# First self-attention of a two-layer decoder: score blocks of 64 by 64 computed by kind and merged by predicated copies on the diagonal blocks

## The chip, the core and the metric

The kernel runs on one core of one Trainium2 chip. The metric is the device time of one execution in microseconds (us). TensorE (PE), VectorE (DVE), ScalarE (ACT), GpSimd (POOL) and the DMA queues (SP) run side by side and are tied together by semaphores that the kernel writes out by hand.

## What is computed

A decoder of two layers over 64 sequences of 128 positions and 128 features, in float32. Each layer has a self-attention, a cross-attention and a feed-forward part, each followed by a residual sum and a layer norm. Only the first part is touched by the change, self-attention with relative positions, 16 heads of 8 features:

```python
def _rel_shift(x):
    B, H, S, L = x.shape
    x = jnp.pad(x, ((0, 0), (0, 0), (0, 0), (1, 0)))
    x = x.reshape(B, H, L + 1, S)
    return x[:, :, 1:S + 1, :]
...
r = _sinusoid_rel_pos(S, dk)
term1 = jnp.einsum('bhqd,bhkd->bhqk', Q, K)
term2 = jnp.einsum('bhqd,kd->bhqk', Q, r)
term3 = jnp.einsum('hd,bhkd->bhk', u, K)[:, :, None, :]
term4 = jnp.einsum('hd,kd->hk', v, r)[None, :, None, :]
scores = (term1 + term3 + _rel_shift(term2 + term4)) / jnp.sqrt(jnp.asarray(dk, dtype=x.dtype))
attn = jax.nn.softmax(scores, axis=-1)
out = jnp.einsum('bhqk,bhkd->bqhd', attn, V).reshape(B, S, H * dv)
return out @ Wo + bo
```

The shift makes a score of one of three kinds: at or below the diagonal (key position k at most the query position q) the position term comes from query q itself; at k = q + 1 it is zero; above that (k > q + 1) it comes from the next query's row.

## The kernel before

The program is six sublayers, run one after another: `self_attention_0`, `cross_attention_0`, `butterfly_ffn`, `attentions_1` (which holds two of them) and `experts_ffn_1`. In `self_attention_0` one turn of a loop starts one sequence on its way, and every engine works in the same turn on up to five different sequences (i is the one that enters, a = i - 1 the one whose scores are computed, t = i - 2, z = i - 3 and w = i - 4 those further on). The first 8 turns are written out, the rest is a loop unrolled by four (`PEEL`, `UNROLL`, `rounds`). The order of the work is the order in which each engine's body writes it; there is no planner.

The scores of a sequence are computed in four chunks c of four heads (`NQ`, `HQ`), 512 columns each, one bank of PSUM:

- PE, `scores(a, par, c)`, L301 and L305: two products over the same 512 columns of `kr` (the keys of the four heads, spread to one head per group of rows, and the position table), one with `ql` (queries for the lower kind) into `pS`, one with `qu` (the next query's rows, the kind above) into `pU`. `pS` has two buffers, taken in turn, `pU` one. PE waits on `s_ex` (the exponentials of the chunk two before have been read from `pS`) and, ahead of the second product, on `s_pu` (`pU` has been read). A float32 product is two instructions in the trace.
- DVE, `soften(a, par, c)`: L406 copies `pU` over `pS` where the mask `above` is set, L411 copies the scores of the kind beside the diagonal (`bs`, one number per row and head, spread along the columns) over `pS` where `beside` is set, L416 takes the negative row maximum of each head. Each waits for the one before by a semaphore (`s_pu`, `s_pe`).
- ACT, `probs`, L478: four exponentials, one per head, and `probsT`, L486, which copies the turned probabilities out of PSUM.
- PE, `turn_probs` (L313) turns the probabilities, and `mix` (L324) multiplies them with the values, four heads at once, each into its own 32 output rows.

Around it in the same turn: PE turns the input (L341), forms keys and values (L348, L349) and queries (L360), and the output projection (L367, L374, L391). DVE divides and norms (L424, L428, L145, L457, L462, L105, L115) and builds `ql` (L442 four times, L450). ACT copies keys (L506) and values (L509) and makes `qb` (L532). POOL spreads the keys over `kr`, once per half g (L566), takes products of neighbouring queries and keys (L600), copies `ql` into `qu` (L605), builds the rows of the kind above (L572, L575), and computes the root for the norm (L134, L138). On DVE a turn runs: L424, L428, chunk 0, L145, chunk 1, L442 and L450, chunk 2, L457 to L115, chunk 3. On POOL it runs: L566 of g = 0 (partitions 0 to 63) once ACT's L506 is there, L600 and L605 twice once DVE's L450 is there, L572 and L575 of g = 0 once ACT's L532 is there, L566 of g = 1 (partitions 64 to 127), L572 and L575 of g = 1, L134, L138.

Of the kernel before, what the change touches and what calls it, by code (L numbers as in the profile page):

```python
# [13 lines left out]
S = 128  # L14
# [16 lines left out]
def awaited(value):  # L31

    return not isinstance(value, int) or value > 0


def in_registers(eng, *values):

    for value in values:
        if not isinstance(value, int):
            eng.to_reg(value)  # L40
# [28 lines left out]
def heads(ap, n):  # L69
    return ap.rearrange("p (h k) -> p h k", h=n)  # L70


def spread(ap, n, where):

    ap = ap.unsqueeze(where)
    shape = list(ap.shape)
    shape[where] = n
    return ap.broadcast_to(shape)
# [70 lines left out]
def self_attention_0(nc, sem, n, x_all, ident, A, ahead, rows_in):  # L149
# [7 lines left out]

    NQ = 4
    HQ = H // NQ
    with ExitStack() as ctx:  # L160
        def sb(name, shape, dt):
            return ctx.enter_context(nc.sbuf_tensor(name, shape, dt))
# [12 lines left out]
        above = sb("a_above", [S, S], U32)  # L175
        beside = sb("a_beside", [S, S], U32)
# [3 lines left out]
        kr = [sb(f"a_kr{k}", [128, H * S], F32) for k in range(2)]  # L180
        vp = [sb(f"a_vp{k}", [S, H, 32], F32) for k in range(4)]
        ql = [sb(f"a_ql{k}", [128, 2, S], F32) for k in range(2)]
# [18 lines left out]
        pU = psum("a_pU", [128, 512])  # L201
# [84 lines left out]
        def _(pe):  # L286
# [3 lines left out]
            def scores(a, par, c):  # L290

                g, half = c // 2, c % 2
                if c == 0:
                    pe.wait_ge(s_ql, a + 1)
                    pe.wait_ge(s_qb, 2 * a + 2)
                if half == 0:
                    pe.wait_ge(s_qu, 2 * a + g + 1)
                    pe.wait_ge(s_kr, 2 * a + g + 1)
                if awaited(4 * a + c - 1):
                    pe.wait_ge(s_ex, 4 * a + c - 1)  # L300
                nc.tensor.matmul(pS[c % 2][:], ql[par][:, g, :], kr[par][:, c * 512:(c + 1) * 512],  # L301
                                 start=True, stop=True)
                if awaited(4 * a + c):
                    pe.wait_ge(s_pu, 4 * a + c)
                nc.tensor.matmul(pU[:], qu[par][:, g, :], kr[par][:, c * 512:(c + 1) * 512],  # L305
                                 start=True, stop=True).then_inc(s_su, 1)

            def turn_probs(a, c):
                pe.wait_ge(s_ex, 4 * a + c + 1)
# [85 lines left out]
        @block.vector  # L395
        def _(dve):
            dve.wait_ge(s_w, 16 * NW)
            dve.wait_ge(s_set, 4)

            def soften(a, par, c):  # L400

                s3 = heads(pS[c % 2][:], HQ)
                in_registers(dve, 4 * a + c + 1)
                dve.wait_ge(s_set, 4)
                dve.wait_ge(s_su, 4 * a + c + 1)
                nc.vector.copy_predicated(s3, spread(above[:], HQ, 1), heads(pU[:], HQ)).then_inc(s_pu, 1)  # L406
                in_registers(dve, 4 * a + c + 1, a + 1)
                dve.wait_ge(s_set, 4)
                dve.wait_ge(s_pu, 4 * a + c + 1)
                dve.wait_ge(s_Bc, a + 1)  # L410
                nc.vector.copy_predicated(s3, spread(beside[:], HQ, 1),  # L411
                                          spread(bs[par][:, 4 * c:4 * c + 4], S, 2)).then_inc(s_pe, 1)
                dve.wait_ge(s_pe, 4 * a + c + 1)
                if awaited(4 * a + c - 3):
                    dve.wait_ge(s_ex, 4 * a + c - 3)
                nc.vector.tensor_reduce(nmx[c][:], s3, AX, ALU.max, negate=True).then_inc(s_mx, 1)  # L416

            def body(i, u, on):
                par = u % 2
                a, z, w, q = i - 1, i - 3, i - 4, 1 - par  # L420
                if on(3):
                    dve.wait_ge(s_ot, z + 1)
                    o4 = pO[:].rearrange("p (h e) -> p h e", h=H)
                    nc.vector.reciprocal(rden[:], o4[:, :, DK]).then_inc(s_rd, 1)  # L424
                    dve.wait_ge(s_rd, z + 1)
                    if awaited(z):
                        dve.wait_ge(s_atp, z)
                    nc.vector.tensor_tensor(heads(att[:], H), o4[:, :, 0:DK], spread(rden[:], DK, 2),  # L428
                                            ALU.mult).then_inc(s_at, 1)
                if on(1):  # L430
                    soften(a, q, 0)
                if on(4):
                    norm_apply(nc, dve, norm, w, par, x_all[:, bass.ds(w, 1), :], y2[par][:].unsqueeze(1))
                if on(1):
                    soften(a, q, 1)
                if on(0):

                    dve.wait_ge(s_qp, i + 1)
                    if awaited(i):
                        dve.wait_ge(s_ql, i)  # L440
                    for k in range(4):
                        nc.vector.scalar_tensor_tensor(t1[:, k, :], pQ[:, k * S:(k + 1) * S], ub[:, k:k + 1], turn[:, k, :],  # L442
                                                       ALU.add, ALU.mult).then_inc(s_t, 1)
                    dve.wait_ge(s_t, 4 * i + 4)
                    if awaited(4 * (i - 1)):
                        dve.wait_ge(s_su, 4 * (i - 1))
                    if awaited(2 * (i - 1)):
                        dve.wait_ge(s_pr, 2 * (i - 1))
                    t4 = t1[:].rearrange("p (g m) q -> p g m q", g=2)
                    nc.vector.tensor_tensor(ql[par][:], t4[:, :, 0, :], t4[:, :, 1, :], ALU.add).then_inc(s_ql, 1)  # L450
                if on(1):
                    soften(a, q, 2)
                if on(3):
                    dve.wait_ge(s_wo, z + 1)
                    if awaited(z - 1):
                        dve.wait_ge(s_y2, z - 1)
                    nc.vector.tensor_tensor(y[q][:], pO[:, 128:256], x_all[:, bass.ds(z, 1), :].rearrange("s b d -> s (b d)"),  # L457
                                            ALU.add).then_inc(s_y, 1)
                    dve.wait_ge(s_y, z + 1)
                    if awaited(z - 1):  # L460
                        dve.wait_ge(norm["normed"], z - 1)
                    nc.vector.tensor_tensor(y2[q][:], y[q][:], bo[:], ALU.add).then_inc(s_y2, 1)  # L462
                    dve.wait_ge(s_y2, z + 1)
                    norm_measure(nc, dve, norm, z, q, y2[q][:].unsqueeze(1))
                if on(1):
                    soften(a, q, 3)
            rounds(dve, n, 4, body)

        @block.scalar
        def _(act):  # L470
# [17 lines left out]
            def body(i, u, on):  # L488
# [48 lines left out]
                    probsT(a, 1)  # L537
                if on(0):
                    act.wait_ge(s_B, i + 1)
                    if awaited(4 * (i - 1)):  # L540
                        act.wait_ge(s_pe, 4 * (i - 1))
                    nc.scalar.copy(bs[par][:], pB).then_inc(s_Bc, 1)
                if on(1):
                    probs(a, 3)
# [1599 lines left out]
```

## Time and profile before

| | us |
|---|---|
| median of 3 runs | 3737.54 |
| lowest, highest | 3733.49, 3742.83 |
| the profiled execution | 3745.17 |
| its span, first to last instruction | 3743.4 |
| PE, DVE, ACT, POOL busy in the span | 3187.5, 2748.2, 2184.4, 2033.0 |
| first self-attention in it (PE's first scores to the last turn's L424) | about 31 to 945 |

An engine's busy time is that of its compute instructions alone. The page names an instruction by its line in the kernel. A matmul's end is modelled, so the distance between the starts of two matmuls is the safer number; PE is the matmul, PEld the load of its weights. The idle time ahead of an instruction is put down to what released it.

### The profile page before, as it was taken

Reading aid. Unit: us, or ns where it says so; the run is one execution under the profiler, and the core shown is the slowest. Engines: PE = TensorE matmul, PEld = TensorE weight load, DVE = VectorE, ACT = ScalarE, POOL = GpSimd, SP = SyncE. Lnnn points to the kernel's source line nnn. Section 1 sums busy time; section 2 is a strip of 40 time slices with the busy share of each in tenths; the row PEclk is TensorE's granted clock in tenths of the full one; section 3 lists DMA queues with packets and bytes.
Section 4 is the critical chain, followed back from the end, with each engine's and each line's share of the span. In section 5 each row is a group of like instructions: output and inputs, shape, how many; then the busy total and the mean of one; then the engine's idle time right before and its main releaser. Section 6 shows DMA issues by size and latency. Waiting matters only on the chain. (4 is left out here: it accounts for less than half of the span.)

```text
span 3743.4 us, 76826 instructions
## 1 busy us (share of the span) xinstructions
PE 3187.5 (85%) x22146; PEld 2200.0 (59%) x22146; DVE 2748.2 (73%) x5247; ACT 2184.4 (58%) x6314; POOL 2033.0 (54%) x1984
## 2 busy tenths in 40 slices
PE   6999999999780889999889988898988986489993
PEld 3555555555660567666666666666666662467772
DVE  5888888888678446888887988888877888224544
ACT  4666666666570336777667776676766775133331
POOL 4666666766236115655555655555555555276335
PEclk9999999999895889999999999999999996589996
DMA  1100000003113110000000000000000001133332
GB/s 51 41 5 4 5 5 4 5 4 119 34 38 111 40 34 10 8 11 9 8 11 8 10 9 8 11 8 8 10 8 8 11 8 36 30 101 97 83 88 69
DMA packets 140894, 109.67 MB, mean 29 GB/s; under 512 B 23931, under 2 KB 126779, under 8 KB 140347
## 3 DMA queue, kind: packets, MB, share of 16 engines
q1 hardware_dynamic: 129616, 87.66, 8.1%
q0 software_dynamic: 8192, 16.79, 1.5%
q8 instruction: 174, 2.85, 0.3%
q10 hardware_dynamic: 2795, 1.41, 0.2%
q14 instruction: 117, 0.96, 0.1%
HBM read 51.28 MB, written 33.55 MB: 23 GB/s over the span
## 5 line engine op out<-in xcount | busy, mean ns | idle before, releaser
L1384 ACT ACTIVATE t_th<-t_args 128x2048 f32<-128x2048 f32 (+1 forms) x320 | 594.8, 1861 | 252.8 <-DVE t_args L1476 235.3
L1616 POOL TENSOR_TENSOR s_pn<-s_p,s_rden 128x512 f32<-128x512 f32 x256 | 266.1, 1040 | 749.9 <-DVE s_rden L1503 737.8
L1603 POOL TENSOR_TENSOR t_args<-t_feat,t_txt 128x2048 f32<-128x2048 f32 (+1 forms) x192 | 653.8, 3406 | 15.0 <-ACT t_th L1384 15.0
L1476 DVE TENSOR_TENSOR t_args<-t_feat,t_txt 128x2048 f32<-128x2048 f32 x128 | 464.6, 3629 | 6.8 <-issue 4.9
L478 ACT ACTIVATE a_pe<-a_pS,a_nmx 128x128 f32<-128x128 f32 x1024 | 290.7, 366 | 281.2 <-DVE a_nmx L416 280.8
L1375 ACT ACTIVATE s_p<-s_pS,s_nm 128x128 f32<-128x128 f32 x1024 | 364.8, 382 | 12.5 <-DVE s_nm L1510 12.4
L1287 PE MATMUL t_pR<-t_th,t_wz 128*32 128x512 f32 (+1 forms) x2560 | 340.5, 607 | 29.3 <-ACT t_th L1384 28.4
L566 POOL TENSOR_TENSOR a_kr<-a_kT,a_hmask 64x1024 f32<-64x1024 f32 x128 | 277.6, 2169 | 122.9 <-ACT a_kT L506 117.9
L1237 PEld LDWEIGHTS s_pP_<-s_xT,s_wa 128*128 128x128 f32 x2048 | 253.5, 194 | 134.8 <-issue 131.1
L1237 PE MATMUL s_pP_<-s_xT,s_wa 128*128 128x128 f32 x2048 | 289.1, 285 | 28.5 <-issue 26.8
L301 PE MATMUL a_pS<-a_kr,a_ql 128*128 128x512 f32 x512 | 271.5, 612 | 32.4 <-ACT a_pe L478 26.4
L1250 PE MATMUL s_pS<-s_xT,s_tT 128*128 128x128 f32 x2048 | 275.3, 277 | 8.0 <-issue 8.0
L1250 PEld LDWEIGHTS s_pS<-s_xT,s_tT 128*128 128x128 f32 x2048 | 272.6, 194 | 9.6
L1242 PE MATMUL s_pP_<-s_wv,s_xT 128*128 128x512 f32 x256 | 163.2, 724 | 118.2 <-DVE s_tT L1489 118.2
L305 PE MATMUL a_pU<-a_kr,a_qu 128*128 128x512 f32 x512 | 262.4, 594 | 0.0
L411 DVE COPY_PREDICATED a_pS<-a_beside,a_bs 128x512 f32<-128x512 uint32 x256 | 242.1, 946 | 24.6 <-issue 3.0
L1489 DVE COPY s_tT<-s_pP_ 128x512 f32<-128x512 f32 x256 | 175.2, 684 | 115.8 <-PE s_pP_ L1237 113.8
L1375 ACT ACTIVATION_READ_ACCUMULATOR s_p<-s_pS,s_nm 128x1 f32 x1024 | 226.7, 221 | 0.0
L2002 DVE TENSOR_TENSOR e_h<-e_sg,e_pU 128x344 f32<-128x344 f32 x160 | 81.8, 511 | 166.5 <-PE e_pU L1833 159.9
L1510 DVE TENSOR_REDUCE s_nm<-s_pS 128x4 f32<-128x512 f32 x256 | 171.5, 670 | 41.7 <-PE s_pS L1250 41.7
L406 DVE COPY_PREDICATED a_pS<-a_above,a_pU 128x512 f32<-128x512 uint32 x256 | 177.3, 693 | 33.6 <-PE a_pU L305 31.8
L1883 ACT ACTIVATE e_sg<-e_pG 128x344 f32<-128x344 f32 x160 | 73.1, 457 | 218.9 <-PE e_pG L1829 218.0
(284 smaller groups left out, 7615.2 us busy)
## 6 DMA issues: line engine op xcount, KB each, us to landing
e_rows_in<-a_blank SPq DMA_DIRECT2D x20, 512.0 KB
e_xb<-e_rows_in SPq DMA_DIRECT2D x40, 256.0 KB, 3.3
e_rows_out<-e_yb SPq DMA_DIRECT2D x40, 256.0 KB, 2.4
b_wu<-in_L_ffn_up_weights SPq DMA_DIRECT2D x9, 512.0 KB, 4.1
b_wd<-in_L_ffn_down_weights SPq DMA_DIRECT2D x9, 512.0 KB, 5.2
a_xs<-x_all SPq DMA_DIRECT2D x64, 64.0 KB, 1.8
c_xs<-x_all SPq DMA_DIRECT2D x64, 64.0 KB
f_xs<-x_all SPq DMA_DIRECT2D x16, 256.0 KB, 2.3
```

The lines of the kernel that those rows point to most:

```text
L301: nc.tensor.matmul(pS[c % 2][:], ql[par][:, g, :], kr[par][:, c * 512:(c + 1) * 512], start=True, stop=True)
L305: nc.tensor.matmul(pU[:], qu[par][:, g, :], kr[par][:, c * 512:(c + 1) * 512], start=True, stop=True).then_inc(s_su, 1)
L478: last = nc.scalar.activation(pe_[c][:, j * S:(j + 1) * S], pS[c % 2][:, j * S:(j + 1) * S], ACT.Exp, bias=nmx[c][:, j:j + 1])
L566: nc.gpsimd.tensor_tensor(heads(kr[par][r, g * 1024:(g + 1) * 1024], 8), spread(kT[par][r, :], 8, 1), spread(hmask[r, :], S, 2), ALU.mult) ...
L1237: last = nc.tensor.matmul(pP[:, j * S:(j + 1) * S], wa[:, HQ * c + j, :], xT[q][:], start=True, stop=True)
L1250: last = nc.tensor.matmul(pS[c % 2][:, j * S:(j + 1) * S], tT[c % 2][:, j * S:(j + 1) * S], xT[par][:], start=False, stop=True, skip_group ...
L1287: last = nc.tensor.matmul(pR[32 * j:32 * j + 32, 0:w * S], wz[:, 31 - r:63 - r], th[TH[k]][:, b0:b0 + w, :].rearrange("p t f -> p (t f)"), ...
L1375: last = nc.scalar.activation(p[c][:, j * S:(j + 1) * S], pS[c % 2][:, j * S:(j + 1) * S], ACT.Exp, bias=nm[c % 2][:, j:j + 1], accum_out= ...
L1384: nc.scalar.activation(th[TH[k]][:, 0:nt, :], args[BUFFER[k][0]][:, 0:nt, :], ACT.Tanh).then_inc(c_th, 1)
L1476: nc.vector.tensor_tensor(args[BUFFER[k][0]][:, 0:nt, :], spread(feat[par][:], nt, 1), spread(txt[par][:, t0:t0 + nt], S, 2), ALU.add).the ...
L1603: nc.gpsimd.tensor_tensor(args[BUFFER[k][0]][:, 0:nt, :], spread(feat[par][:], nt, 1), spread(txt[par][:, t0:t0 + nt], S, 2), ALU.add).the ...
L1616: nc.gpsimd.tensor_tensor(heads(pn[cc % 2][:], HQ), heads(p[cc][:], HQ), spread(rden[cc][:], S, 2), ALU.mult).then_inc(s_pn, 1)
```

## The change

The score matrix of a head, 128 queries by 128 keys, is taken as four blocks of 64 by 64. For keys 0 to 63 all 128 queries get the lower kind. For keys 64 to 127, queries 0 to 63 get the kind above (straight into `pS`) and queries 64 to 127 the lower kind. Into `pU` goes the kind above for the two diagonal blocks alone, at 256 columns. The copies then run over the diagonal blocks, one instruction for each half of the rows; the copy of the kind beside the diagonal covers keys 1 to 64 in the upper half, to include key 64 of query 63. The semaphores `s_pu` and `s_pe` now count two per chunk.

```diff
+    HALF = S // 2
...
-                nc.tensor.matmul(pS[c % 2][:], ql[par][:, g, :], kr[par][:, c * 512:(c + 1) * 512],
-                                 start=True, stop=True)
-                if awaited(4 * a + c):
-                    pe.wait_ge(s_pu, 4 * a + c)
-                nc.tensor.matmul(pU[:], qu[par][:, g, :], kr[par][:, c * 512:(c + 1) * 512],
-                                 start=True, stop=True).then_inc(s_su, 1)
+                keys = heads(kr[par][:, c * 512:(c + 1) * 512], HQ)
+                early, late = keys[:, :, 0:HALF], keys[:, :, HALF:S]
+                put = heads(pS[c % 2][:], HQ)
+                nc.tensor.matmul(put[:, :, 0:HALF], ql[par][:, g, :], early, start=True, stop=True)
+                nc.tensor.matmul(put[0:HALF, :, HALF:S], qu[par][:, g, 0:HALF], late, start=True, stop=True)
+                nc.tensor.matmul(put[HALF:S, :, HALF:S], ql[par][:, g, HALF:S], late, start=True, stop=True)
+                if awaited(2 * (4 * a + c)):
+                    pe.wait_ge(s_pu, 2 * (4 * a + c))
+                nc.tensor.matmul(pU[0:HALF, 0:HQ * HALF], qu[par][:, g, 0:HALF], early, start=True, stop=True)
+                nc.tensor.matmul(pU[HALF:S, 0:HQ * HALF], qu[par][:, g, HALF:S], late, start=True, stop=True).then_inc(s_su, 1)
...
-                nc.vector.copy_predicated(s3, spread(above[:], HQ, 1), heads(pU[:], HQ)).then_inc(s_pu, 1)
-                in_registers(dve, 4 * a + c + 1, a + 1)
+                for r in (slice(0, HALF), slice(HALF, S)):
+                    nc.vector.copy_predicated(s3[r, :, r], spread(above[r, r], HQ, 1), heads(pU[r, 0:HQ * HALF], HQ)).then_inc(s_pu, 1)
+                in_registers(dve, 2 * (4 * a + c + 1), a + 1)
                 dve.wait_ge(s_set, 4)
-                dve.wait_ge(s_pu, 4 * a + c + 1)
+                dve.wait_ge(s_pu, 2 * (4 * a + c + 1))
                 dve.wait_ge(s_Bc, a + 1)
-                nc.vector.copy_predicated(s3, spread(beside[:], HQ, 1),
-                                          spread(bs[par][:, 4 * c:4 * c + 4], S, 2)).then_inc(s_pe, 1)
-                dve.wait_ge(s_pe, 4 * a + c + 1)
+                for r, k in ((slice(0, HALF), slice(1, HALF + 1)), (slice(HALF, S), slice(HALF, S))):
+                    nc.vector.copy_predicated(s3[r, :, k], spread(beside[r, k], HQ, 1),
+                                              spread(bs[par][r, 4 * c:4 * c + 4], HALF, 2)).then_inc(s_pe, 1)
+                in_registers(dve, 2 * (4 * a + c + 1))
+                dve.wait_ge(s_set, 4)
+                dve.wait_ge(s_pe, 2 * (4 * a + c + 1))
...
-                    if awaited(4 * (i - 1)):
-                        act.wait_ge(s_pe, 4 * (i - 1))
+                    if awaited(8 * (i - 1)):
+                        act.wait_ge(s_pe, 8 * (i - 1))
```

## Rows read from the trace of the kernel before

**Rows 1.** Instructions of line 424: count, duration in ns, first and last start (us).
```profile
L424 DVE RECIPROCAL a_rden<-a_pO x64: 245/247/256, 58.3 to 945.4; 128x16 f32<-128x16 f32 x64
```

**Rows 2.** Windows, one turn each: length, busy PE, PEld, DVE, ACT, POOL; clock, DMA.
```profile
501.60:514.98 13.38, 13.38 (x87) 7.71 (x86) 11.39 (x26) 9.20 (x30) 10.11 (x13) 1.00 0.02 5
514.98:531.82 16.84, 15.28 (x101) 8.40 (x99) 14.81 (x25) 9.13 (x30) 11.34 (x14) 1.00 0.01 4
531.82:544.81 12.99, 11.68 (x72) 7.04 (x73) 11.44 (x26) 9.00 (x30) 7.34 (x11) 1.00 0.02 5
```

**Rows 3.** Waits of DVE from 501.60 to 514.98: us in total, times, longest.
```profile
DVE a_pS L406 <- PE a_pU L305: 0.3, 1, 0.3
```

**Rows 4.** Instructions by line: count, minimum, median and maximum duration in ns.
```profile
L406 DVE COPY_PREDICATED a_pS<-a_above,a_pU x256: 684/695/697, 34.7 to 937.3; 128x512 f32<-128x512 uint32 x128
...
L411 DVE COPY_PREDICATED a_pS<-a_beside,a_bs x256: 699/701/2436, 35.5 to 938.1; 128x512 f32<-128x512 uint32 x128
...
L442 DVE SCALAR_TENSOR_TENSOR a_t<-a_pQ,a_ub,a_turn x4: 340/341/341, 507.9 to 508.7; 128x128 f32<-128x128 f32 x4
```

**Rows 5.** Timeline of PE, 505 to 509.5: start, us, engine, line, what, count.
```profile
505.45 0.60 PE L313 MATMUL a_pT_<-ident,a_pe 128*128 128x128 f32 x4
505.98 0.43 PE L324 MATMUL a_pA<-a_pT,a_vp 128*32 128x128 f32 x8
506.33 1.16 PE L360 MATMUL a_pQ<-a_xT,a_wq 128*128 128x128 f32 x8
...
507.33 1.02 PE L301 MATMUL a_pS<-a_kr,a_ql 128*128 128x512 f32 x2
...
509.05 0.27 PE L367 MATMUL a_pO<-ident,a_att 128*128 128x128 f32 x1
```

**Rows 6.** Timeline of DVE and POOL in a turn of 13.38 us.
```profile
504.18 0.69 DVE L416 TENSOR_REDUCE a_nmx<-a_pS 128x4 f32<-128x512 f32 x1
...
505.45 0.35 DVE L145 TENSOR_SCALAR x_all<-a_y,a_mv,a_rstd 128x128 f32 x1 [0.58 <-POOL a_rstd L138]
505.72 0.69 DVE L406 COPY_PREDICATED a_pS<-a_above,a_pU 128x512 f32<-128x512 uint32 x1
...
506.50 0.70 DVE L411 COPY_PREDICATED a_pS<-a_beside,a_bs 128x512 f32<-128x512 uint32 x1
506.58 2.36 POOL L566 TENSOR_TENSOR a_kr<-a_kT,a_hmask 64x1024 f32<-64x1024 f32 x1 [1.16 <-ACT a_kT L506]
...
509.17 0.43 DVE L450 TENSOR_TENSOR a_ql<-a_t 128x256 f32<-128x256 f32 x1
...
509.51 0.69 DVE L406 COPY_PREDICATED a_pS<-a_above,a_pU 128x512 f32<-128x512 uint32 x1
...
511.11 0.69 DVE L416 TENSOR_REDUCE a_nmx<-a_pS 128x4 f32<-128x512 f32 x1
...
512.34 0.72 POOL L572 TENSOR_TENSOR a_t<-a_qb,a_turn 64x254 f32<-64x254 f32 x1 [0.31 <-ACT a_qb L532]
...
512.85 0.70 DVE L406 COPY_PREDICATED a_pS<-a_above,a_pU 128x512 f32<-128x512 uint32 x1
...
513.63 0.70 DVE L411 COPY_PREDICATED a_pS<-a_beside,a_bs 128x512 f32<-128x512 uint32 x1
513.67 2.41 POOL L566 TENSOR_TENSOR a_kr<-a_kT,a_hmask 64x1024 f32<-64x1024 f32 x1
```

**Rows 7.** Timeline of DVE and POOL in the turn of 16.84 us.
```profile
519.96 1.89 POOL L566 TENSOR_TENSOR a_kr<-a_kT,a_hmask 64x1024 f32<-64x1024 f32 x1 [1.16 <-ACT a_kT L506]
519.98 2.43 DVE L411 COPY_PREDICATED a_pS<-a_beside,a_bs 128x512 f32<-128x512 uint32 x1 [0.20 <-issue]
...
528.73 1.90 POOL L566 TENSOR_TENSOR a_kr<-a_kT,a_hmask 64x1024 f32<-64x1024 f32 x1
...
528.84 2.34 DVE L411 COPY_PREDICATED a_pS<-a_beside,a_bs 128x512 f32<-128x512 uint32 x1
```

## The prediction

> **What bounds the kernel now.** I read the windows first, to find the stage and its tempo. The first self-attention occupies the first quarter of the span; its 64 loop turns, read off the start of one instruction that each turn has once (L424, 58.3 to 945.4, 63 intervals), come every 14.08 us [rows 1]. Nothing after 945 us is touched, so the edit is worth 64 times what it does to that 14.08.
>
> Next the windows cut at L424, one turn each. A plain turn lasts 13.38 us [rows 2] and PE is busy for all of it: PE is the bound. DVE works 11.39 us of it, and its real waits are 0.58 for POOL's L138 [rows 6] and 0.33 for PE's L305 [rows 3]. So if nothing but DVE's own queue limited a turn, it would last 13.38 - 0.91 = 12.47 us. PE and DVE stand 0.9 us apart. In steady state one turn in four lasts 16.84 us, 3.46 more, and the one behind it 12.99; in the long one PE idles and DVE is busy 14.81 [rows 2].
>
> Last the timeline, for those 3.46. The second predicated copy (L411, mask and data both in SBUF) has a median of 701 ns and a maximum of 2436; the first (L406, data in PSUM) is never above 697 [rows 4]. The long ones stand where POOL's key spreading L566 began first: L566 at 519.96, L411 at 519.98 and 2.43 long; again 528.73 and 528.84, 2.34 long [rows 7]. Where L411 began first (506.50 against 506.58) it kept its 0.70 and L566 took 2.36 instead of 1.89 [rows 6, 7]. So one of the two holds the other off; who starts first wins, and the winner lets go 0.14 us before its recorded end (519.96 + 1.89 = 521.85, against 519.98 + 2.43 - 0.70 = 521.71). Two such losses, 1.73 + 1.64 = 3.37, explain the long turn. The present kernel wins most of these races, by 0.08 us.
>
> **The change, part by part.** *TensorE.* Before, a chunk of four heads streams 2 x 512 columns in four instructions, 507.33 to 509.05 = 1.72 us [rows 5], or 0.43 for 512 columns and one pass. After, there are five products of 256 columns. The first uses the full width: 2 x 0.215 = 0.43. The other four are 64 outputs wide and lie in two pairs on different output halves. The nearest row is L324, four products of 128 columns on four different output quarters: it takes 0.35 to the next instruction, where one after the other they would take two passes of 512 columns, 0.86. So I let each pair run at once: 3 x 0.43 = 1.29 a chunk, 1.72 less in a turn. Against it stands the changeover of widths. Around L324 there is 0.09 before it (505.45 + 4 x 0.11 = 505.89, against 505.98), 0.35 - 0.21 in it (128 columns take 0.43 / 4 = 0.107, twice) and 0.14 in the 8 instructions behind it (506.33 to 507.33 is 1.00 for 0.86): 0.37 for in and out, 0.18 one way [rows 5]. Four chunks change over on the way in, three on the way out (the first is followed by L324, which changes over today too): 7 x 0.18 = 1.3. PE's turn becomes 13.38 - 1.72 + 1.3 = 13.0; at the bounds 11.7 (changeovers free) and 13.38 + 1.72 + 1.3 = 16.4 (pairs not at once). I take 13.0, by the L324 row. The wait on the put semaphore now stands ahead of the last pair only; behind it are queued the turns of probabilities, and it is met early once DVE is the slower engine.
>
> *DVE, copies.* No element work is saved in time: each 128-row copy of 4 x 128 becomes two 64-row copies of 4 x 64, and a row's elements go one after another. 512 elements take 0.69; 256 take 0.43 (L450) [rows 4, 6]. So two cost 0.86 instead of 0.69. How close the second follows the first is not shown for this form. The lower bound is L442, four independent ones of 341 ns whose starts run from 507.9 to 508.7, 0.27 apart and so 0.07 before the last one's end: some 0.08 saved [rows 4]. The upper is end to start. I take the upper, since the new semaphore sums of each chunk have no price of their own in it. A group then goes from 0.78 start to start (505.72 to 506.50) to 0.43 + 0.43 + 0.08 = 0.94, +0.16; eight groups a turn +1.28 (lower bound +0.64; upper, with the 0.20 of issue idle once seen at 519.98 in each of four chunks, +2.1 [rows 7]). DVE's own turn becomes 12.47 + 1.28 = 13.75, with 13.1 and 14.6 as ends. That is above PE's 13.0: the bound moves to DVE, and PE's saving is not cashed.
>
> The Trainium skill, "VectorE: DVE Perf Modes", section "Two Vector instructions with no wait between them", says that an instruction whose output begins in another group of 32 partitions than the last one's is held until all earlier ones have finished. Both halves of each pair would be held, so by the rule the sum is 13.75; by the overlap of the L442 row it would be 13.1. No run so far shows which.
>
> *DVE against POOL.* L411 is split, so a loss can now be had twice in a group, and a POOL instruction that waits during the first half can go ahead of the second. Take the end of L450 (509.60) as zero. POOL's chain hangs on it: L572 at 2.74, L566 at 4.07, 1.89 long, so held until 5.96, let go at 5.82 [rows 6]. Chunk 2 on DVE: first copies at -0.09, second ones at 0.85 and 1.28, end 1.71; POOL's short copies and products fall in between and I give them, with L462's against L572, 0.3 together (0 to 0.5). The reduction starts at 2.0; it is 1.74 from there to chunk 3 (511.11 to 512.85), so 3.8; its second copies come at 4.7. L566 has been there since 4.07. Today L411 is there at 4.03 and wins; then it would lose by 0.6, wait 1.1 until 5.82, and its second half would wait 0.4 more for the L572 that queued meanwhile. That is 1.5; POOL may be up to 0.5 earlier, having lost less to chunk 2, so 1.3. If L566 fell between the halves instead, it would be 1.74. Bounds: 0 and 1.74.
> Chunk 1: L566 of the other half starts 2.40 after the reduction of chunk 0 (504.18 to 506.58), through ACT. DVE without its wait for L138 starts chunk 1's first copies 0.69 + 0.27 = 0.96 after that reduction's start, the second ones at 1.90 and 2.33: the second half is there 0.07 ahead of L566 and wins. It is a near thing.
> Sum: 12.47 + 1.28 + 0.3 + 1.3 = 15.35 us a turn, against 14.08: +1.27, times 64 = +81 us. ACT and DMA do the same work as before, with idle time enough (ACT busy 9.20 of 13.38), and cost nothing.
>
> The Trainium skill, "SBUF — State Buffer", section "Who interferes with whom", calls the pair of ports that VectorE and GpSimd share an exclusive lock, held for the full instruction. The trace agrees for copies of full height (2.43 against 0.70 us); by that rule the rival by halves below falls and the sum above stands.
>
> **The rivals.** *(B) Chunk 1 is lost too.* If the halves or the new waits take 0.07 more than I count, L566 arrives before the second half, which then waits 1.74 in every turn: 17.1 us, +193. For it: the margin, and that such a race was lost by 0.02 in the long turn. Against: without L138's wait DVE is early.
> *(C) The pairs do not run at once.* Then PE is the bound at 16.4 and hides DVE's losses: +2.3, +149 us. Against it stands the L324 row; for it, that no row has 64-wide tiles.
> *(D) Faster: the races are not lost.* If chunk 3's second copies reach the ports before L566, or DVE's waiting half goes ahead of a waiting POOL, DVE runs at 13.1 to 13.75, and today's 3.46 per four turns are gone: -21 to -62 us. It decides from the point where POOL's L566 comes 1.1 us later against DVE than worked out, or the copies a tenth shorter each and the phase elsewhere. For it: phases are set by differences of tenths, and the chain PE-ACT-POOL may settle otherwise.
> *(E) Contention by halves.* L566 of chunk 3 works on partitions 64 to 127, so only the second half would wait, some 0.3 to 0.6: 14.1 to 14.4, 0 to +20 us.
> *(F) It does not do what it says*: the scores and their places stay, only their producers change; I give it nothing of its own.
>
> **How the numbers follow.** The profiled execution has a span of 3743.4 and a time of 3745.2, 0.2% over the median 3737.5. 3745.2 + 81 = 3826; on the median's scale 3737.5 + 81 = 3818. Chances: main case 0.39 (3780 to 3850), B 0.18 (3930), C 0.12 (3887), D 0.22 (3676 to 3716), E 0.09 (3738 to 3758). The 80% range takes in the main case, C, E, half of B and the upper part of D: 3705 to 3930. Faster by over 0.3% (below 3726): D, 0.22, and a little of E's neighbourhood, 0.23. Within 0.3%, about what a measurement can tell from no change: 0.08. Slower: 0.69.
>
> **What would show it.** Turns at L424 of 15.2 to 15.5 us, PE idle in each of them and waiting for ACT's L478; DVE busy or held nearly throughout. The two new second copies: medians near 0.43 but in chunk 3 a first half of 1.3 to 1.7 us beside L566. The new first copies at 0.43, starts 0.43 apart or 0.35 (the pairing step). On PE, starts of a pair's members a few ns apart (at once) or 0.2 or 0.4 apart (C). Wrong if PE is still busy throughout a turn (C), if chunk 1 has a 2 us copy each turn (B), or if no second copy is over 0.8 (D).

## The result and the profile after

The changed kernel takes 3916.95 us (median of 4 runs, 3913.74 to 3925.34) against 3735.51 for the kernel before (4 runs, 3728.07 to 3742.83): 1.0489 of it, 95% interval 1.0461 to 1.0517, about 181 us slower. The forecast was slower by 80 us, 3818 us, with a range of 3705 to 3930: the sign and the range hold, the size was less than half of the true one.

The page of the profiled execution (3920.06 us, span 3918.3), engines first, then the groups that answer to [rows 4]:

```profile
PE 3247.2 (83%) x23682; PEld 2246.2 (57%) x23682; DVE 2941.2 (75%) x5759; ACT 2190.0 (56%) x6314; POOL 1970.2 (50%) x1984
...
L418 DVE COPY_PREDICATED a_pS<-a_beside,a_bs 64x256 f32<-64x256 uint32 x512 | 326.4, 637 | 32.7 <-issue 3.2
...
L305 PE MATMUL a_pS<-a_kr,a_ql 128*128 128x256 f32 x512 | 170.1, 415 | 127.2 <-ACT a_pe L487 123.6
...
L412 DVE COPY_PREDICATED a_pS<-a_above,a_pU 64x256 f32<-64x256 uint32 x512 | 220.5, 431 | 30.6 <-PE a_pU L311 15.0
```

DVE is busy 193 us longer than before. The copies are now L412 and L418, 512 of each, and PE waits 124 us ahead of L305 for ACT's exponentials, which follow DVE's maxima: PE is no longer the bound. The instruction that each turn has once is now L433; under it the two copies, all with minimum, median and maximum in ns:

```profile
L433 DVE RECIPROCAL a_rden<-a_pO x64: 247/248/258, 66.2 to 1137.0; 128x16 f32<-128x16 f32 x64
...
L412 DVE COPY_PREDICATED a_pS<-a_above,a_pU x512: 420/431/440, 33.9 to 1128.3; 64x256 f32<-64x256 uint32 x171
...
L418 DVE COPY_PREDICATED a_pS<-a_beside,a_bs x512: 424/437/2177, 34.9 to 1129.3; 64x256 f32<-64x256 uint32 x171
```

A turn takes (1137.0 - 66.2) / 63 = 17.00 us, against 14.08 [rows 1]: 2.92 more, where 1.27 was forecast. Two turns as windows (length, busy PE, PEld, DVE, ACT, POOL, then the granted clock), to set beside [rows 2]:

```profile
461.30:478.31 17.01, 14.69 (x110) 8.72 (x110) 14.61 (x33) 9.43 (x31) 8.95 (x13) 0.90 0.02 4
478.31:495.33 17.02, 14.85 (x110) 8.78 (x110) 15.20 (x32) 9.02 (x30) 8.51 (x12) 0.90 0.00 0
```

PE idles over 2 us of each and its clock is no longer granted in full (0.90 against 1.00). The timeline of DVE in the first of them, chunk 1 to chunk 3:

```profile
464.58 0.35 DVE L145 TENSOR_SCALAR x_all<-a_y,a_mv,a_rstd 128x128 f32 x1
464.96 0.89 DVE L412 COPY_PREDICATED a_pS<-a_above,a_pU 64x256 f32<-64x256 uint32 x2
465.94 0.89 DVE L418 COPY_PREDICATED a_pS<-a_beside,a_bs 64x256 f32<-64x256 uint32 x2
467.03 0.69 DVE L425 TENSOR_REDUCE a_nmx<-a_pS 128x4 f32<-128x512 f32 x1 [0.20 <-DVE a_pS L418]
468.33 1.12 DVE L451 SCALAR_TENSOR_TENSOR a_t<-a_pQ,a_ub,a_turn 128x128 f32<-128x128 f32 x4 [0.61 <-PE a_pQ L365]
...
473.26 0.65 DVE L471 TENSOR_TENSOR a_y<-a_y,a_bo 128x128 f32<-128x128 f32 x1
...
475.52 1.91 DVE L418 COPY_PREDICATED a_pS<-a_beside,a_bs 64x256 f32<-64x256 uint32 x2
477.51 0.69 DVE L425 TENSOR_REDUCE a_nmx<-a_pS 128x4 f32<-128x512 f32 x1
```

An undisturbed chunk goes from 464.96 to 467.03, 2.07 us, where it went from 505.72 [rows 6] to 507.32, 1.60, before:

```profile
507.32 0.69 DVE L416 TENSOR_REDUCE a_nmx<-a_pS 128x4 f32<-128x512 f32 x1
507.93 1.12 DVE L442 SCALAR_TENSOR_TENSOR a_t<-a_pQ,a_ub,a_turn 128x128 f32<-128x128 f32 x4
```

In chunk 3 the pair L418 takes 1.91 instead of 0.89. The long losses are in chunk 1 of other turns, as here, where the second half began 0.45 after 482.88 and POOL's key spreading (now L575) was 0.1 ahead of it:

```profile
482.88 2.55 DVE L418 COPY_PREDICATED a_pS<-a_beside,a_bs 64x256 f32<-64x256 uint32 x2
483.24 1.89 POOL L575 TENSOR_TENSOR a_kr<-a_kT,a_hmask 64x1024 f32<-64x1024 f32 x1 [4.47 <-ACT a_kT L515]
```

By place, the excess of L418 over 431 ns comes in a turn to 0.77 us for the second half of chunk 1 (over 1.5 us long in 30 of 64 turns), 0.14 in chunk 2, 0.35 and 0.37 for the halves of chunk 3: 1.63. The norm's L471, whose two inputs lie in SBUF too, adds 0.32 over its 291 ns (L462 before: 0.02). The two places trade: a steady turn that wins chunk 1 loses 1.0 us in chunk 3 and lasts 16.96 us on average, one that loses chunk 1 loses 0.5 or less there and lasts 17.64. On PE, one chunk of the new products (start, us):

```profile
485.02 0.60 PE L305 MATMUL a_pS<-a_kr,a_ql 128*128 128x256 f32 x2
485.55 0.43 PE L306 MATMUL a_pS<-a_kr,a_qu 128*64 128x256 f32 x1
485.56 0.43 PE L307 MATMUL a_pS<-a_kr,a_ql 128*64 128x256 f32 x1
...
486.04 0.38 PE L310 MATMUL a_pU<-a_kr,a_qu 128*64 128x256 f32 x1
486.04 0.38 PE L311 MATMUL a_pU<-a_kr,a_qu 128*64 128x256 f32 x1
...
486.57 0.33 PE L372 MATMUL a_pO<-ident,a_att 128*128 128x128 f32 x1
```

The members of a pair start 0.01 apart: they do run at once. The chunk takes 486.57 - 485.02 = 1.55 instead of 1.72 [rows 5].

### The profile page after: what moved, and what is told of

It reads as the page before. It is cut to its first block and busy times, and to the rows that moved or that the text cites. A ratio compares the mean times of both kernels' runs of the same rounds, so it can differ in the third digit from the quotient of the medians.

```text
span 3918.3 us, 80862 instructions
## 1 busy us (share of the span) xinstructions
PE 3247.2 (83%) x23682; PEld 2246.2 (57%) x23682; DVE 2941.2 (75%) x5759; ACT 2190.0 (56%) x6314; POOL 1970.2 (50%) x1984
## 5 line engine op out<-in xcount | busy, mean ns | idle before, releaser
L1485 DVE TENSOR_TENSOR t_args<-t_feat,t_txt 128x2048 f32<-128x2048 f32 x128 | 489.0, 3820 | 6.8 <-issue 4.9
L575 POOL TENSOR_TENSOR a_kr<-a_kT,a_hmask 64x1024 f32<-64x1024 f32 x128 | 246.6, 1927 | 315.4 <-ACT a_kT L515 310.4
L1296 PE MATMUL t_pR<-t_th,t_wz 128*32 128x512 f32 (+1 forms) x2560 | 340.9, 607 | 29.4 <-ACT t_th L1393 28.5
L418 DVE COPY_PREDICATED a_pS<-a_beside,a_bs 64x256 f32<-64x256 uint32 x512 | 326.4, 637 | 32.7 <-issue 3.2
L1246 PEld LDWEIGHTS s_pP_<-s_xT,s_wa 128*128 128x128 f32 x2048 | 253.5, 194 | 106.0 <-issue 102.3
L1246 PE MATMUL s_pP_<-s_xT,s_wa 128*128 128x128 f32 x2048 | 288.2, 284 | 1.8 <-ACT s_v L1414 1.1
L305 PE MATMUL a_pS<-a_kr,a_ql 128*128 128x256 f32 x512 | 170.1, 415 | 127.2 <-ACT a_pe L487 123.6
L412 DVE COPY_PREDICATED a_pS<-a_above,a_pU 64x256 f32<-64x256 uint32 x512 | 220.5, 431 | 30.6 <-PE a_pU L311 15.0
L425 DVE TENSOR_REDUCE a_nmx<-a_pS 128x4 f32<-128x512 f32 x256 | 177.1, 692 | 40.8 <-DVE a_pS L418 32.9
```

The source lines that it names most:

```text
L412: nc.vector.copy_predicated(s3[r, :, r], spread(above[r, r], HQ, 1), heads(pU[r, 0:HQ * HALF], HQ)).then_inc(s_pu, 1)
L418: nc.vector.copy_predicated(s3[r, :, k], spread(beside[r, k], HQ, 1), spread(bs[par][r, 4 * c:4 * c + 4], HALF, 2)).then_inc(s_pe, 1)
L575: nc.gpsimd.tensor_tensor(heads(kr[par][r, g * 1024:(g + 1) * 1024], 8), spread(kT[par][r, :], 8, 1), spread(hmask[r, :], S, 2), ALU.mult) ...
L1246: last = nc.tensor.matmul(pP[:, j * S:(j + 1) * S], wa[:, HQ * c + j, :], xT[q][:], start=True, stop=True)
L1296: last = nc.tensor.matmul(pR[32 * j:32 * j + 32, 0:w * S], wz[:, 31 - r:63 - r], th[TH[k]][:, b0:b0 + w, :].rearrange("p t f -> p (t f)"), ...
L1485: nc.vector.tensor_tensor(args[BUFFER[k][0]][:, 0:nt, :], spread(feat[par][:], nt, 1), spread(txt[par][:, t0:t0 + nt], S, 2), ALU.add).the ...
```

## The experiments

Two theories stood at the start. S: DVE's copies, split by rows, are the new bound, and their splitting and the hold-off by POOL are the cost. R: PE is the cost, by narrow products, changeovers and a lower clock. Within S two shares had to be told apart, splitting and hold-off, and within splitting the number of instructions and their start row. Turns are worked out from first and last start of the once-a-turn instruction, as above; ratios are to the kernel before in the same comparison, with the 95% interval (its median was 3735.51 us beside the changed kernel, 3734.24 to 3748.38 beside the others, so ratios compare better than times). "Halves" and "heads" say how a copy is split, "blocks" means the products of the change, "no hold-off" takes the data of the second copy from PSUM and so leaves out the kind beside the diagonal, "guarded" adds waits on POOL.

| kernel | us | ratio | turn, us |
|---|---|---|---|
| changed kernel | 3916.95 | 1.0489 (1.0461 to 1.0517) | 17.00 |
| halves alone | 3962.45 | 1.0573 (1.0555 to 1.0591) | 17.22 |
| split by heads | 3935.60 | 1.0493 (1.0475 to 1.0510) | 16.82 |
| changed, no hold-off | 3773.07 | 1.0063 (1.0047 to 1.0080) | 14.79 |
| blocks, whole copies | 3741.86 | 0.9982 (0.9973 to 0.9992) | 14.29 |
| before, no hold-off | 3679.19 | 0.9854 (0.9829 to 0.9880) | 13.20 |
| heads, no hold-off | 3696.05 | 0.9898 (0.9875 to 0.9920) | 13.27 |
| before, guarded | 3712.20 | 0.9931 (0.9907 to 0.9955) | 13.63 |
| blocks, guarded | 3696.33 | 0.9891 (0.9869 to 0.9912) | 13.62 |
| changed, guarded | 3813.73 | 1.0189 (1.0174 to 1.0205) | 15.41 |
| blocks, no hold-off | 3639.84 | 0.9728 (0.9713 to 0.9743) | 12.71 |
| blocks, guarded, root moved | 3655.30 | 0.9764 (0.9750 to 0.9778) | 12.88 |
| before, guarded, root moved | 3691.12 | 0.9864 (0.9849 to 0.9879) | 13.18 |

**The DVE half of the change alone** (old products, copies by halves of the rows):

```diff
-                nc.vector.copy_predicated(s3, spread(above[:], HQ, 1), heads(pU[:], HQ)).then_inc(s_pu, 1)
+                u3 = heads(pU[:], HQ)
+                for r in (slice(0, HALF), slice(HALF, S)):
+                    nc.vector.copy_predicated(s3[r, :, r], spread(above[r, r], HQ, 1), u3[r, :, r]).then_inc(s_pu, 1)
...
-                nc.vector.copy_predicated(s3, spread(beside[:], HQ, 1),
-                                          spread(bs[par][:, 4 * c:4 * c + 4], S, 2)).then_inc(s_pe, 1)
+                for r, k in ((slice(0, HALF), slice(1, HALF + 1)), (slice(HALF, S), slice(HALF, S))):
+                    nc.vector.copy_predicated(s3[r, :, k], spread(beside[r, k], HQ, 1),
+                                              spread(bs[par][r, 4 * c:4 * c + 4], HALF, 2)).then_inc(s_pe, 1)
```

> The kernel before with the DVE half of the change alone: two full products of 512 columns as before, but the copies run over the two diagonal blocks, two of 64 rows each. The block of keys 64 to 127 for queries 0 to 63 keeps the lower kind. Theory S (what costs is the splitting of the copies by rows, on DVE: 8 instead of 4 starts of copies a turn, each at the end of the last one, and what follows them held too): about the time of the changed kernel, 3880 to 3930 us, turns of 16.7 to 17.2 us. Theory R (what costs is PE: narrow products, changeovers of width, a lower granted clock): below 3800.

Measured 3962 us, even above S's range: the DVE half by itself makes the whole loss, and more. Of its copies L415 the second half in chunk 1 is over 1.5 us long in 62 of 64 turns. R falls, and the lower clock with it: between 120 and 1100 us this run is granted 1.00 and loses more than the changed kernel, which is granted 0.92 there (first this run, then the changed kernel):

```profile
120.00:1100.00 980.00, 799.56 (x4813) 428.58 (x4812) 875.37 (x1790) 499.39 (x1680) 482.76 (x672) 1.00 0.03 10
```
```profile
120.00:1100.00 980.00, 821.74 (x6259) 484.79 (x6257) 852.95 (x1819) 523.54 (x1706) 493.55 (x684) 0.92 0.04 15
```

```profile
L430 DVE RECIPROCAL a_rden<-a_pO x64: 245/247/257, 66.8 to 1151.9; 128x16 f32<-128x16 f32 x64
...
L415 DVE COPY_PREDICATED a_pS<-a_beside,a_bs x512: 424/437/2102, 35.7 to 1144.7; 64x256 f32<-64x256 uint32 x171
```

**The PE half of the change alone** (new products, copies of full height):

```diff
+                put, over = heads(pS[c % 2][:], HQ), heads(pU[:], HQ)
...
+                nc.tensor.matmul(over[0:HALF, :, 0:HALF], qu[par][:, g, 0:HALF], early, start=True, stop=True)
+                nc.tensor.matmul(over[HALF:S, :, HALF:S], qu[par][:, g, HALF:S], late, start=True, stop=True).then_inc(s_su, 1)
...
-    c["above"] = (q[None, :] > q[:, None] + 1).astype(np.uint32)
+    c["above"] = ((q[None, :] > q[:, None] + 1) & (q[None, :] // 64 == q[:, None] // 64)).astype(np.uint32)
```

> The PE half of the change alone: the five products of 256 columns as in the changed kernel, the products of the kind above laid at their own places in a cleared bank, and the two copies of full height as before, with the mask cut to the diagonal blocks. The result is the full computation. S: PE's turn is 13.0 or less, DVE's 12.5, and what is left is the races with POOL: 3680 to 3745 us. R: above 3800.

Measured 0.9982: as fast as before. Its turns come at 14.29 where the kernel before has 14.08, and the part behind the stage was 26 us shorter. Its second copies lose 1.28 us a turn to POOL, where the kernel before loses 0.98. That PE's saving exists behind these races is shown only by the runs without them, further down.

```profile
L419 DVE COPY_PREDICATED a_pS<-a_beside,a_bs x256: 699/702/2440, 34.9 to 951.7; 128x512 f32<-128x512 uint32 x128
```

**The same number of copies, split by heads** (all 128 rows in each; the second copy is split likewise):

```diff
+                for h in (slice(0, HQ // 2), slice(HQ // 2, HQ)):
+                    nc.vector.copy_predicated(s3[:, h, :], spread(above[:], HQ // 2, 1), u3[:, h, :]).then_inc(s_pu, 1)
```

> The kernel before, each copy split in two by heads instead of by rows: 2 x 256 elements in all 128 rows, as many instructions and semaphore counts as in the changed kernel, the same start row for all. If the start row matters (S), the second copy starts 0.35 after the first instead of 0.45 and the instruction behind a chunk is not held: about 1.5 us a turn less than with halves by rows, 3780 to 3850 us. If only the number of instructions matters: within 15 us of the run with halves alone.

Measured 3936 us: as slow as the changed kernel, and neither of the two outcomes that I had set against each other (3780 to 3850, or within 15 us of the 3962 of halves alone). The second copy does follow sooner (a pair takes 0.76 instead of 0.89), but the losses to POOL hide it. Here they are 2.3 us a turn in the second copies alone, and POOL's L578 holds L468, 0.82 instead of 0.29:

```profile
445.60 0.76 DVE L408 COPY_PREDICATED a_pS<-a_above,a_pU 128x256 f32<-128x256 uint32 x2
446.57 0.98 DVE L415 COPY_PREDICATED a_pS<-a_beside,a_bs 128x256 f32<-128x256 uint32 x2 [0.21 <-issue]
447.75 0.69 DVE L422 TENSOR_REDUCE a_nmx<-a_pS 128x4 f32<-128x512 f32 x1 [0.20 <-DVE a_pS L415]
...
448.63 0.73 POOL L578 TENSOR_TENSOR a_t<-a_qb,a_turn 64x254 f32<-64x254 f32 x1 [0.93 <-ACT a_qb L538]
448.68 0.82 DVE L468 TENSOR_TENSOR a_y<-a_y,a_bo 128x128 f32<-128x128 f32 x1
```

So splitting had to be measured without the hold-off.

**The changed kernel without the hold-off** (one of the two SBUF inputs gone):

```diff
-                    nc.vector.copy_predicated(s3[r, :, k], spread(beside[r, k], HQ, 1),
-                                              spread(bs[par][r, 4 * c:4 * c + 4], HALF, 2)).then_inc(s_pe, 1)
+                    nc.vector.copy_predicated(s3[r, :, k], spread(beside[r, k], HQ, 1), s3[r, :, k]).then_inc(s_pe, 1)
```

> The changed kernel, with the copies of the kind beside the diagonal taking their data from the score bank in PSUM itself (so these scores stay what the products gave; the kind beside is left out). It takes one of the two SBUF inputs away and nothing else. If the hold-off between POOL and these copies is what I read, no copy is longer than 0.45 us and the turn falls by the 1.5 us of excess in them: 15.2 to 15.5 us, 3800 to 3830. If nearly all of the loss is hold-off (rival B, 3 us a turn): about 3720. If it is none of it: 3917.

Measured 3773 us, 14.79 a turn, below the range that I expected: the stage ends 146 us earlier (991.1 against 1137.0) with one input of one copy gone. No copy is over 440 ns long:

```profile
L432 DVE RECIPROCAL a_rden<-a_pO x64: 247/247/258, 59.6 to 991.1; 128x16 f32<-128x16 f32 x64
...
L418 DVE COPY_PREDICATED a_pS<-a_beside,a_pS x512: 420/432/440, 35.0 to 984.4; 64x256 f32<-64x256 uint32 x171
```

It is more than the excess in those copies (1.6 us a turn): with it go most of what L471 lost (0.32 us a turn, now 0.06), DVE's waits for PE and PE's lost clock, granted at 1.00 again in the window below. The timeline of chunk 1 and what follows it is DVE's own turn, laid bare. There is no wait for another engine in it, and the steady turns last 14.94 to 15.03 us (the mean of 14.79 takes in the short last ones):

```profile
450.00:465.00 15.00, 13.28 (x111) 7.92 (x111) 13.06 (x33) 8.94 (x31) 8.32 (x12) 1.00 0.01 4
```
```profile
451.79 0.34 DVE L145 TENSOR_SCALAR x_all<-a_y,a_mv,a_rstd 128x128 f32 x1
452.16 0.89 DVE L412 COPY_PREDICATED a_pS<-a_above,a_pU 64x256 f32<-64x256 uint32 x2
453.15 0.89 DVE L418 COPY_PREDICATED a_pS<-a_beside,a_pS 64x256 f32<-64x256 uint32 x2
454.23 0.69 DVE L424 TENSOR_REDUCE a_nmx<-a_pS 128x4 f32<-128x512 f32 x1 [0.20 <-DVE a_pS L418]
454.96 1.13 DVE L450 SCALAR_TENSOR_TENSOR a_t<-a_pQ,a_ub,a_turn 128x128 f32<-128x128 f32 x4
456.21 0.43 DVE L458 TENSOR_TENSOR a_ql<-a_t 128x256 f32<-128x256 f32 x1
456.67 0.89 DVE L412 COPY_PREDICATED a_pS<-a_above,a_pU 64x256 f32<-64x256 uint32 x2
```

**The kernel before without the hold-off**, by the same edit on its full copy:

> The kernel before, its copy of the kind beside the diagonal taking its data from the score bank in PSUM (that kind is left out). It gives the kernel before without the hold-off, to set against the changed kernel without it (14.79 us a turn). If the hold-off cost the kernel before only its 3.46 us in four turns: 13.4 us a turn, 44 us under before, 0.988 of it; then the splitting by itself is worth 1.4 us a turn and the hold-off is worth 2.2 us a turn in the changed kernel against 0.7 in the one before. Against it: PE's turn may be shorter than 13.38 once nothing holds it.

Measured 13.20 us a turn, PE busy in all of the window. So the 2.92 us between the two kernels split into 14.79 - 13.20 = 1.59 for the splitting and (17.00 - 14.79) - (14.08 - 13.20) = 2.21 - 0.88 = 1.33 for more hold-off.

```profile
450.00:463.30 13.30, 13.30 (x88) 7.70 (x87) 11.51 (x25) 9.22 (x30) 8.32 (x13) 1.00 0.02 5
```

**Split by heads without the hold-off**, to tell the start row from the number of instructions:

> The kernel before with each copy split in two by heads (all 128 rows), and no hold-off (data from PSUM, the kind beside is left out). If the start row is what makes the halves by rows dear (0.45 from first to second instead of 0.34, and 0.1 behind every chunk), DVE's own turn is 12.47 + 4 x 0.2 = 13.3 us and PE's 13.38 binds: 13.4 to 13.6 us a turn, 0.99 of before. If the number of instructions is what counts: 14.8 us a turn as in the changed kernel without hold-off, 1.01 of before.

Measured 13.27 a turn. With as many instructions and semaphore counts as the changed kernel has, it is 1.5 us a turn faster, though its products are the old, longer ones: the start row is what makes the halves by rows dear. A chunk's copies and what follows:

```profile
442.19 0.43 DVE L456 TENSOR_TENSOR a_ql<-a_t 128x256 f32<-128x256 f32 x1
442.70 0.76 DVE L408 COPY_PREDICATED a_pS<-a_above,a_pU 128x256 f32<-128x256 uint32 x2
443.55 0.76 DVE L415 COPY_PREDICATED a_pS<-a_beside,a_pS 128x256 f32<-128x256 uint32 x2
444.50 0.69 DVE L422 TENSOR_REDUCE a_nmx<-a_pS 128x4 f32<-128x512 f32 x1 [0.20 <-DVE a_pS L415]
```

442.70 to 444.50 is 1.80 against 2.07 with halves by rows. The 0.20 idle ahead of the reduction stands here too, so it goes with the two instructions and their waits, not with the start row. (PE is busy for 728.80 of the 730 us from 100 to 830 of this run, so it may bind there, and DVE's own turn is not read from the 13.27.) With the hold-off the same kernel takes 16.82: 3.55 us a turn more, where whole copies cost 0.88. Of the 3.55, 2.5 are in the held instructions and 1.0 in DVE's waits for PE's products, which come late behind them.

**Guards on POOL.** The key spreading waits until DVE is through the second copy of chunk 1, or of chunk 3; the counts are doubled for the changed kernel.

```diff
+                    if on(1):
+                        pool.wait_ge(s_pe, 1 * (4 * (i - 1) + 2))
                     keys(i, par, 0)
...
+                    if on(1):
+                        pool.wait_ge(s_pe, 1 * (4 * (i - 1) + 4))
                     keys(i, par, 1)
```

> The kernel before, the full computation, with two waits added on POOL: the key spreading of the first half waits until DVE's second copy of chunk 1 is done, that of the second half until that of chunk 3 is done, so the 1.9 us instruction never begins ahead of a copy. If the races are the cost and POOL has the time: 13.4 to 13.6 us a turn, 0.988 to 0.992 of before. If POOL's delay comes back through the root for the norm (DVE's wait for L138) or the rows of the kind above: no gain or a loss.

> The changed kernel, the full computation, with the two waits on POOL (key spreading only behind DVE's chunk 1 and behind its chunk 3). If the 1.9 us instruction beginning ahead of a second copy is what the hold-off consists of, most of the 2.2 us a turn goes: 15.0 to 15.5 us a turn, 1.01 to 1.02 of before. If the short POOL instructions do as much, or POOL becomes the bound: 16 us or more.

The kernel before gains 0.7% and the changed one falls from 17.00 to 15.41, 1.59 of its 2.21 us of hold-off. What is left in its second copies is 0.61 us a turn, in chunks 0 and 2, beside POOL's short instructions: 14.79 + 0.61 = 15.40. So the long instruction of POOL is most of the hold-off and the short ones are the rest. In the kernel before the gain was a little less than I expected; the copies of chunk 0 were now held instead, up to 1244 ns, and DVE waited for L138 again.

> The block products with copies of full height (the full computation), with the same two waits on POOL. If they keep POOL from winning, the turn is the 12.74 us of its shortest turns to 13.1: 0.977 to 0.983 of before, faster than both kernels. If POOL's chain is then the bound: 13.5 or more.

Measured 13.62, not the 12.74 to 13.1 that I expected. The loss was visible in one row, DVE's waits from 100 to 880 us (in total, times, longest): the second guard delays POOL's root for the norm.

```profile
DVE x_all L145 <- POOL a_rstd L138: 80.4, 57, 1.5
```

**The root moved** ahead of the second guard, where POOL stood idle:

```diff
                     above_rows(i, par, 0)
+                    if on(3):
+                        norm_root(nc, pool, norm, z, q, s_qu, 2 * i + 1)
+                        pool.wait_ge(norm['rstd_done'], i - 2)
...
-                if on(3):
-                    norm_root(nc, pool, norm, z, q, s_qu if on(0) else None, 2 * i + 2 if on(0) else 0)
+                if on(3) and not on(0):
+                    norm_root(nc, pool, norm, z, q)
```

> Block products, full height copies, the two waits on POOL, and POOL's two instructions for the norm's root moved ahead of the second wait, where POOL stood idle 1.4 us (the full computation). In the run without the move DVE waited 1.4 us a turn for that root; that wait should go and the turn fall from 13.68 to 12.7 to 12.9 us: 0.974 to 0.98 of before, the fastest of all. If POOL's delay comes back elsewhere: 13.3 or more.

> The same two waits and the same move on the kernel before with its full products: the difference from the run above is the PE part of the change alone, without long races. PE binds at 13.2 to 13.4 us a turn, 0.985 to 0.99 of before; if it comes out at the time of the run above, the PE part is worth nothing.

> Block products, copies of full height, no hold-off (data from PSUM, the kind beside is left out). It gives the PE part of the change alone without the races: PE's turn falls from 13.2 by 1.72 minus seven changeovers. At 0.15 each: 12.5 us, and DVE's own turn of 12.5 is as long: 12.5 to 12.8, 0.974 to 0.98 of before. If the pairs gained nothing: 13.2.

All three came out within 0.02 us a turn of what I expected: 12.88, 13.18 and 12.71. Block products with copies of full height, both guards and the moved root take 0.9764 of the kernel before, 85 us less, with the full computation: faster than both kernels. PE is busy 729.74 of 730 us in it, and POOL's order shows the root in the former gap:

```profile
100.00:830.00 730.00, 729.74 (x6186) 443.82 (x6186) 666.46 (x1349) 510.65 (x1685) 532.56 (x675) 1.00 0.04 11
```
```profile
446.89 0.46 POOL L583 TENSOR_TENSOR a_qu<-a_t 64x127 f32<-64x127 f32 x1
447.54 0.22 POOL L134 TENSOR_SCALAR a_vare<-a_mv 128x1 f32<-128x1 f32 x1 [0.19 <-POOL a_qu L583]
447.84 0.86 POOL L138 TENSOR_TENSOR a_rstd<-a_vare,a_power 128x1 f32<-128x1 f32 x1
448.86 1.90 POOL L574 TENSOR_TENSOR a_kr<-a_kT,a_hmask 64x1024 f32<-64x1024 f32 x1 [0.16 <-POOL a_rstd L138]
```

What the PE half of the change is worth by itself follows twice: 13.20 - 12.71 = 0.49 without hold-off, 13.18 - 12.88 = 0.30 with the guards, that is 19 to 31 us in the stage. The two guarded kernels differ by more in whole, 36 us (3691.12 - 3655.30), because the untouched part of the program is shorter too (see the end).

## Why the prediction was right, and where it was wrong

The forecast was 1.27 us a turn and the result 2.92. Of the 1.65 between them, 14.79 - 13.75 = 1.04 is DVE's own turn and 2.21 - 1.6 = 0.61 the hold-off by POOL.

**What bounds the kernel: right.** Without the hold-off the kernel before runs at PE's pace, 13.20 us (the plain turn read was 13.38), and the long turns are gone. The hold-off's price, 3.46 us in four turns less the 0.39 that the turn behind gives back (12.99 against 13.38), is 0.77 a turn; measured 0.88.

**TensorE: right.** The pairs run at once (0.01 apart). Forecast -1.72 + 1.3 = -0.4 us a turn, measured -0.49 where nothing else is in the way (12.71 against 13.20). Rival C is out.

**DVE's copies: the step that failed.** The prediction lets a group go from 0.78 to 0.94, +0.16, eight groups a turn +1.28, and makes DVE's own turn 13.75, bounds 13.1 to 14.6. The steady turns without hold-off last 15.0, beyond the upper bound, and the mean of all, 14.79, too. The price of one copy (0.43) was right, and the first group was 0.98 to 0.99 for 0.94 (452.16 to 453.15). Two things were too small or missing. First, the chunks: the forecast makes one 1.60 + 0.32 = 1.92, measured 2.06 to 2.07, with the reduction 1.08 behind the second group where 0.82 + 0.16 = 0.98 was counted. Over four chunks that is +1.82 and not +1.28. Second, and larger, the neighbours, priced at nothing: each first instruction behind a chunk, or behind one that overlapped it before, starts 0.11 or 0.12 later. L450 is 0.73 behind the reduction where L442 was 0.61 (507.32 to 507.93), L412 is 0.37 behind L145 for 0.27, and 0.46 behind L458 for 0.34 [rows 6 for the last two]. There are seven such places in a turn, 0.80 together. 12.47 + 1.82 + 0.80 = 15.1, against the 15.0 of the steady turns. I had priced the copies and not their neighbours.

The Trainium skill, "VectorE: DVE Perf Modes", section "Two Vector instructions with no wait between them", says that an instruction is held until all before it are through when an input or its output begins in another group of 32 partitions than the last read from that memory, or the last output into it. The runs without hold-off agree: 0.89 for a pair that changes rows, 0.76 for one that does not, and L412 not ahead of the end of L458 (0.46 behind the start of an instruction of 0.43). The rule holds the neighbours as well as the halves. I had applied it to the halves only, and the neighbours' 0.80 us a turn was missing from the sum.

**DVE against POOL: right in kind, 0.6 too small, and in other places.** Forecast 0.3 + 1.3 + 0 = 1.6 us a turn; measured 2.21. Chunk 3, the main term at 1.3, cost 0.72 on average and 1.0 where chunk 1 was won, as the forecast has it; chunk 2 and L471 cost 0.14 + 0.32 for 0.3. Chunk 1, said to be won by 0.07 and "a near thing", was lost, mostly by about 0.1, in 30 of 64 turns, 0.77 us a turn. POOL's key spreading came 2.4 us or more behind the reduction of chunk 0 in nearly all turns, 2.40 as counted with the DVE half alone, but the second half came mostly at 2.54 and not at 2.33: the first error again. The remaining 0.3 or so are waits of DVE for PE, such as the 0.61 for L365 in the turn shown. PE's clock had dropped in that turn, but what it cost by itself is open.

**The rivals.** B's number, 3930 us, is within 13 us of the result, and that is luck. Its condition came true (the halves took more than 0.07 longer than counted), but chunk 1 was lost in half of the turns, not all, and the sum is 14.79 + 2.21, not 15.35 + 1.74; nearly every turn was lost only with the DVE half alone. D (races not lost) would have needed DVE's own turn below 14.08; the run without any hold-off is still slower than before, 1.0063. E, contention by halves, is out: the losing half of chunk 1 works on partitions 64 to 127 and POOL's instruction there on 0 to 63, and in chunk 3 the first half was held too (0.35 us a turn).

**The sum.** 2.92 us a turn, 191.6 us to the last turn's start with what the first turns add (1137.0 against 945.4), less 16.7 us in the part that was not edited (3918.3 - 1137.0 = 2781.3 against 2798.0). "Nothing after 945 us is touched" was true of the code and not of its time.

## What to carry to other kernels

Halving the rows of a short VectorE instruction saved nothing here: 256 elements a row took 437 ns on 64 rows and 434 on 128, and only fewer elements a row took less (0.43 for 256, 0.70 for 512). Two such halves at different start rows cost 0.89 for a pair and delayed what stood behind them by 0.11 to 0.12 at each of seven places. If a split is needed, one by heads costs less by itself (13.27 against 14.79 us a turn), though nearly as much as one by rows where POOL can still slip in (16.82 against 17.00). Price a split with its neighbours: the instruction behind it, and one more chance for another engine to slip in between. Where two engines hold each other off and the winner is the one who starts first, look who wins by how little; a semaphore that fixes the order, with the delayed engine's urgent work moved ahead of it, was worth more here (1.4% on the old products) than the change on PE (1.0% on top of it).

## What was not expected of the hardware

- The granted clock of PE, 1.00 in the whole stage before, was 0.90 in the two turns shown, where PE had waited up to 2.25 us at a time for ACT. In parts of them products ran at half pace, the 1.2 GHz level (two L353 in 0.80 us at 464.60, where two L348 took 0.39 at 505.00). The clock was 1.00 again without the hold-off (450 to 465 us of that run). What it cost by itself was not tried; the DVE half alone lost more at 1.00.
- A split copy invites the hold-off: 3.55 us a turn with two copies by heads, waits for PE included, 0.88 with whole ones, the same data and masks.
- The untouched rest of the program took 2798.0 us before, 2781.3 after and 2779.2 in the fastest full kernel (3648.8 - 869.6). It goes with the products: 2772 to 2783 us in the profiled executions of all seven kernels with the block products, 2787 to 2812 in all seven with the old ones. In the second layer PE stood idle 28.5 us ahead of L1237 before and 1.8 ahead of the same line after (L1246), and so in every kernel of either kind (28 to 30, and 1.8). One line moved the other way: L1485 was busy 489.0 us after (3820 ns each), as L1476 464.6 us before (3629 ns). What makes the products of one stage reach into the others was not tried and stays open.
